# Cross-attention and feed-forward layer: context, x, mask, residual rows and output moved from SyncE's DMA queue to ScalarE's

**Profile.** The page is one execution under the profiler, slowest core; times in us unless marked ns, Lnnn a source line. Parts: engine busy times, 40 slices in busy tenths (PEclk is TensorE's granted clock), DMA queues, the critical chain, the costliest instruction groups (busy, mean ns, idle before and its releaser), DMA issues.

```text
span 682.2 us, 15008 instructions
## 1 busy us (share of the span) xinstructions
PE 646.3 (95%) x5208; PEld 478.0 (70%) x5208; DVE 482.0 (71%) x1175; ACT 459.4 (67%) x1156; POOL 226.7 (33%) x455
## 2 busy tenths in 40 slices
...
DMA packets 80586, 58.68 MB, mean 86 GB/s; under 512 B 57984, under 2 KB 67968, under 8 KB 79872
## 3 DMA queue, kind: packets, MB, share of 16 engines
...
HBM read 41.85 MB, written 3.68 MB: 67 GB/s over the span
## 4 chain that ended last, share of the span: by engine, by line
PE 44%; issue 10%; DMA 9%; DVE 8%; POOL 4%; ACT 2%; SPq 1%; DVEq 0%; POOLq 0%; ACTq 0%
PE ps_ring L1068 16%; PE ps_t L1102 6%; PE ps_ring L1174 5%; PE ps_ring L1187 5%; PE ps_s L1095 4%; PE ps_t L1114 3%; DMA q_dram<-cols 2%; DMA oqT<-o_q 2%; PE ps_s L1163 2%; DMA rs_in<-row_sum 1%; PE ps_ring L1136 1%; DVE cols L841 1%; DVE probs L870 1%; DMA out<-y 1%; PE ps_ring L1061 1%
## 5 line engine op out<-in xcount | busy, mean ns | idle before, releaser
L715 ACT ACTIVATE probs<-probs,neg_max 112x375 f32<-112x375 f32 x256 | 153.7, 603 | 41.3 <-DVE neg_max L870 39.9
L870 DVE CUSTOM_DVE_ANT_0 probs<-ps_s,mask_in 112x375 f32<-112x375 f32 x256 | 130.1, 543 | 58.6 <-PE ps_s L1095 39.3
L725 ACT ACTIVATE pT<-ps_t 125x336 f32<-125x336 f32 x256 | 108.9, 444 | 61.6 <-PE ps_t L1102 60.6
L1102 PEld LDWEIGHTS ps_t<-ident,probs 112*125 112x125 f32 x768 | 109.6, 190 | 46.2 <-ACT probs L715 17.4
L1102 PE MATMUL ps_t<-ident,probs 112*125 112x112 f32 x768 | 120.0, 279 | 13.2 <-ACT pT L725 8.1
L1068 PE MATMUL ps_ring<-ctx_hi,wk_hi 128*128 128x376 f32 x256 | 90.3, 353 | 4.6 <-DVE y L897 1.9
L634 POOL TENSOR_TENSOR ctx_lo<-ctx_in,ctx_hi 128x376 fp32r<-128x376 f32 x60 | 63.6, 1071 | 75.5 <-ACT ctx_hi L693 68.6
L1068 PE MATMUL ps_ring<-ctx_hi,wk_lo 128*128 128x376 f32 x256 | 85.5, 334 | 0.0
L1068 PE MATMUL ps_ring<-ctx_lo,wk_hi 128*128 128x376 f32 x256 | 85.4, 334 | 0.0
L1068 PE MATMUL ps_ring<-wv_hi,ctx_hi 128*125 128x512 f32 x192 | 80.1, 417 | 0.7 <-DVE wv_lo L763 0.7
L1068 PE MATMUL ps_ring<-wv_lo,ctx_hi 128*125 128x512 f32 x192 | 76.9, 401 | 0.0
...
## 6 DMA issues: line engine op xcount, KB each, us to landing
...
```

Of the source, the lines that this page charges most:

```text
L715: nc.scalar.activation(probs[:, hd % SP_RING, :], probs[:, hd % SP_RING, :], ACT.Exp, scale=-1.0, bias=neg_max[:, b % 2, hd:hd + 1], accum ...
L725: nc.scalar.activation(pT[0:LR, hd % PT_RING, :], att_bank("T", b, hd)[0:LR, 0:LC * N], ACT.Copy).then_inc(pT_s, 1)
L870: nc.vector.tensor_tensor_reduce(out=probs[:, hd % SP_RING, :], in0=ps_s[hd % HG][0:N, 0:L], in1=mask_in[:, b % 2, :], scale=-1.0, scalar= ...
L1102: last = nc.tensor.transpose(bank[0:LR, lc * N:(lc + 1) * N], probs[:, hd % SP_RING, lc * LR:(lc + 1) * LR], ident[0:N, 0:N])
```

**Starting point.**

- median of 2 runs: 684.38 us (684.11 to 684.66)
- the profiled execution: 684.54 us
- its span in the trace: 682.2 us
- granted TensorE clock, mean: 0.985
- read from HBM, written: 41.85 MB, 3.68 MB
- DMA issues of the five kinds the diff moves: context 32, x 16, mask 16, residual rows 14, output 14

**Computes.**

```python
def w8a8(x, w, b):                       # rows of x and of w rounded to 127 levels
    qx, sx = dyn_quant(x); qw, sw = quant_weight(w)
    return einsum('bnc,oc->bno', qx, qw) * (sx * sw[:, 0]) + b
def xattn(x, cond, mask):
    q = w8a8(x, wq, bq); k = cond @ wk.T + bk; v = cond @ wv.T + bv      # 16 heads of 32
    return w8a8(softmax(q @ k.T / sqrt(32) + mask) @ v, wo, bo)
x = x + xattn(layernorm(x), ctx, mask)
# ffn: rows of x and of gelu(...) rounded row by row, W1 and W2 with one scale each
x = x + quant_linear(gelu(quant_linear(layernorm(x), W1, B1)), W2, B2)
```

**Modification.** The units that load a context half, x, the mask and the residual rows, and the unit that stores the output (named `down` in SyncE's list, `store` in ScalarE's), are issued by ScalarE (`act.dma_start`) in place of SyncE (`sp.dma_start`). Sizes, buffers and semaphores stay. The weights, the transposes and the small moves stay with SyncE. All five lists of units are written anew; the starts and ends of some of them stand here, each in one piece.

```diff
 SP_UNITS = """
-load_wq 0.0 load_wk 0.0 prepare 0.0 ctx_load 0.0 prepare 0.1 load_col 0.0 prepare 0.2 ctx_load 0.1 load_wk 0.1 x_load 0.0 prepare
-0.3 load_wo 0.0 load_wv 0.0 load_col 0.1 prepare 0.6 load_wv 0.1 w_load 0.0 ctx_load 1.0 1.1 w_load 0.1 x_load 1.0 xs_out 0.0
...
+load_col 0.0 load_wk 0.0 load_col 0.1 load_wk 0.1 load_wq 0.0 load_wv 0.0 0.1 load_row 0.0 load_wo 0.0 prepare 0.0 0.1 0.2 0.3
+xs_out 0.0 load_row 0.1 prepare 0.6 w_load 0.0 x_T 0.0 w_load 0.1 xs_in 0.0 w_load 0.2 0.3 prepare 0.8 xs_out 1.0 xs_in 1.0 x_T
...
 ACT_UNITS = """
-split 0.0 0.1 w_hi 0.0 split 0.2 0.3 w_hi 0.1 k 0.0 w_hi 0.2 0.3 k 0.1 0.2 w_evac 0.0 0.1 0.2 split 1.0 1.1 1.2 w_evac 0.3 split
...
+ctx_load 0.0 0.1 x_load 0.0 split 0.0 0.1 0.2 0.3 w_hi 0.0 0.1 ctx_load 1.0 x_load 1.0 ctx_load 1.1 w_hi 0.2 k 0.0 xres_load 0.0 k
+0.1 w_hi 0.3 split 1.0 k 0.2 0.3 w_evac 0.0 0.1 0.2 split 1.1 w_evac 0.3 split 1.2 ctx_load 2.0 mask_load 0.0 v 0.0 split 1.3 v
...
+15.2 T 15.13 gelu 12.3 T 15.14 15.15 PV 15.3 h_quant 12.0 store 11.3 gelu 13.0 13.1 13.2 13.3 store 12.3 h_quant 13.0 store 13.3
...
 PE_UNITS = """
-warm 0.0 0.1 0.2 0.3 0.4 0.5 0.6 0.7 0.8 0.9 0.10 0.11 0.12 k 0.0 0.1 0.2 w_T 0.0 warm 0.13 w_T 0.1 0.2 warm 0.14 w_T 0.3 k 0.3 v
...
+warm 0.0 0.1 0.2 0.3 0.4 0.5 0.6 0.7 0.8 k 0.0 warm 0.9 k 0.1 0.2 0.3 warm 0.10 w_T 0.0 0.1 warm 0.11 w_T 0.2 warm 0.12 w_T 0.3 v
...
@@ -464,10 +465,6 @@
 
         @block.sync
         def _(sp):
-            def load_ctx(b, i):
-                sp.dma_start(ctx_in[:, 2 * i:2 * i + 2, 0:L], ctxT[b, 2 * i * P:2 * (i + 1) * P, :].rearrange("(k p) l -> p k l", p=P)
-                             ).then_inc(ctx_in_s[i], 16)
-
             def load_half(stage, w, n, i):
 
                 sp.dma_start(stage[:, i * F // 2:(i + 1) * F // 2].rearrange("p (k n) -> p k n", k=KC // 2),
@@ -520,20 +517,6 @@
                     sp.wait_ge(w_quant, 8)
                     sp.dma_start(b1_row[:, :], b1.partition_broadcast(P)).then_inc(b1_in, 16)
 
-            def x_load(b, i):
-                wait_for(sp, x_norm_s, b)
-                sp.dma_start(x_in[:], x[b]).then_inc(x_in_s, 16)
-
-            def ctx_load(b, i):
-                if b >= 1:
-                    sp.wait_ge(ctx_lo_s, 4 * (b - 1) + 2 * i + 2)
-                    sp.wait_ge(ctx_hi_s, 4 * (b - 1) + 2 * i + 2)
-                load_ctx(b, i)
-
-            def mask_load(b, i):
-                wait_for(sp, masked, 16 * (b - 1))
-                sp.dma_start(mask_in[:, b % 2, :], mask[b]).then_inc(mask_in_s[b % 2], 16)
-
             def xs_out(b, i):
                 sp.wait_ge(x_s_s, b + 1)
                 wait_for(sp, xs_in_s, 16 * (b - 1))
@@ -556,10 +539,6 @@
                     wait_for(sp, r_sum_s, t - 1)
                     sp.dma_start(rs_in[at:at + n, t % 2, :], row_sum[r:r + n, b % 2, :]).then_inc(rs_in_s[t % 2], 16)
 
-            def xres_load(t, i):
-                wait_for(sp, y_s_s, t)
-                sp.dma_start(xres[:], x_rows[t * P:(t + 1) * P, :]).then_inc(xres_in, 16)
-
             def o_T(t, i):
                 sp.wait_ge(o_quant_s, t + 1)
                 wait_for(sp, op_pe, t)
@@ -575,14 +554,10 @@
                 wait_for(sp, down_pe, t)
                 sp.dma_start(hT[:, 8 * i:8 * i + 8, :], h_q[:, i * F // 2:(i + 1) * F // 2], transpose=True).then_inc(hT_s, 16)
 
-            def down(t, i):
-                sp.wait_ge(out_s, t + 1)
-                sp.dma_start(out_rows[t * P:(t + 1) * P, :], y[t % 2]).then_inc(stored[t % 2], 16)
-
             units = {"load_wk": load_wk, "load_wv": load_wv, "load_wq": load_wq, "load_wo": load_wo, "load_col": load_col,
-                     "load_row": load_row, "w_load": w_load, "prepare": prepare, "x_load": x_load, "ctx_load": ctx_load, "mask_load": mask_load,
-                     "xs_out": xs_out, "xs_in": xs_in, "x_T": x_T, "r_move": r_move, "xres_load": xres_load, "o_T": o_T,
-                     "y_T": y_T, "h_T": h_T, "down": down}
+                     "load_row": load_row, "w_load": w_load, "prepare": prepare,
+                     "xs_out": xs_out, "xs_in": xs_in, "x_T": x_T, "r_move": r_move, "o_T": o_T,
+                     "y_T": y_T, "h_T": h_T}
             run(sp, units, SP_UNITS)
             for n in range(2):
                 sp.wait_ge(stored[n], 16 * (TILES // 2))
@@ -747,7 +722,34 @@
                 wait_for(act, hT_s, 32 * t)
                 nc.scalar.activation(h_q[:, F // 2:F], rows, ACT.Identity, bias=round_down[:]).then_inc(h_quant_s, 1)
 
-            units = {"w_hi": w_hi_half, "w_evac": w_evac, "so": so, "split": split_hi, "k": k, "v": v, "S": S, "T": T, "PV": PV, "gelu": gelu,
+            def load_ctx(b, i):
+                act.dma_start(ctx_in[:, 2 * i:2 * i + 2, 0:L], ctxT[b, 2 * i * P:2 * (i + 1) * P, :].rearrange("(k p) l -> p k l", p=P)
+                             ).then_inc(ctx_in_s[i], 16)
+
+            def x_load(b, i):
+                wait_for(act, x_norm_s, b)
+                act.dma_start(x_in[:], x[b]).then_inc(x_in_s, 16)
+
+            def ctx_load(b, i):
+                if b >= 1:
+                    act.wait_ge(ctx_lo_s, 4 * (b - 1) + 2 * i + 2)
+                    act.wait_ge(ctx_hi_s, 4 * (b - 1) + 2 * i + 2)
+                load_ctx(b, i)
+
+            def mask_load(b, i):
+                wait_for(act, masked, 16 * (b - 1))
+                act.dma_start(mask_in[:, b % 2, :], mask[b]).then_inc(mask_in_s[b % 2], 16)
+
+            def xres_load(t, i):
+                wait_for(act, y_s_s, t)
+                act.dma_start(xres[:], x_rows[t * P:(t + 1) * P, :]).then_inc(xres_in, 16)
+
+            def store(t, i):
+                act.wait_ge(out_s, t + 1)
+                act.dma_start(out_rows[t * P:(t + 1) * P, :], y[t % 2]).then_inc(stored[t % 2], 16)
+
+            units = {"x_load": x_load, "ctx_load": ctx_load, "mask_load": mask_load, "xres_load": xres_load, "store": store,
+                     "w_hi": w_hi_half, "w_evac": w_evac, "so": so, "split": split_hi, "k": k, "v": v, "S": S, "T": T, "PV": PV, "gelu": gelu,
                      "h_quant": h_quant}
             run(act, units, ACT_UNITS)
```

More of the change, by code:

```diff
@@ L43 @@
[L43 to L54, removed]
@@ L59 @@
+xs_out 14.0 xs_in 14.0 h_T 9.0 9.1 y_T 10.0 r_move 13.0 h_T 10.0 o_T 11.0 h_T 10.1 xs_out 15.0 xs_in 15.0 x_T 15.0 y_T 11.0 r_move
+14.0 h_T 11.0 11.1 o_T 12.0 y_T 12.0 r_move 15.0 h_T 12.0 12.1
 """
 POOL_UNITS = """
-x_norm 0.0 split 1.0 x_quant 0.0 split 1.1 1.2 1.3 x_norm 1.0 split 2.0 q 0.0 x_quant 1.0 split 2.1 2.2 residual 0.0 split 2.3
-x_norm 2.0 q 1.0 split 3.0 x_quant 2.0 split 3.1 x_norm 3.0 split 3.2 3.3 q 2.0 x_quant 3.0 split 4.0 y_norm 0.0 split 4.1 4.2
-x_norm 4.0 q 3.0 split 4.3 x_quant 4.0 residual 1.0 y_quant 0.0 y_norm 1.0 x_norm 5.0 q 4.0 split 5.0 x_quant 5.0 residual 2.0
@@ L64 @@
[L64 to L71, removed]
@@ L72 @@
-12.0 q 15.0 y_norm 12.0 y_quant 12.0 residual 13.0 y_quant 13.0
+x_norm 0.0 x_quant 0.0 split 1.0 1.1 1.2 x_norm 1.0 split 1.3 q 0.0 split 2.0 x_quant 1.0 split 2.1 2.2 2.3 q 1.0 x_norm 2.0 split
+3.0 3.1 x_quant 2.0 residual 0.0 split 3.2 x_norm 3.0 split 3.3 q 2.0 x_quant 3.0 split 4.0 y_norm 0.0 x_norm 4.0 split 4.1 q 3.0
+split 4.2 4.3 y_quant 0.0 x_quant 4.0 residual 1.0 split 5.0 y_norm 1.0 x_norm 5.0 split 5.1 q 4.0 residual 2.0 split 5.2 5.3
+x_quant 5.0 split 6.0 6.1 y_norm 2.0 x_norm 6.0 split 6.2 y_quant 1.0 residual 3.0 split 6.3 q 5.0 y_quant 2.0 x_quant 6.0 split
@@ new lines @@
+7.0 x_norm 7.0 y_norm 3.0 split 7.1 7.2 residual 4.0 q 6.0 split 7.3 x_quant 7.0 y_quant 3.0 split 8.0 8.1 8.2 x_norm 8.0 y_norm
+4.0 y_quant 4.0 q 7.0 split 8.3 x_quant 8.0 residual 5.0 split 9.0 y_norm 5.0 split 9.1 9.2 x_norm 9.0 q 8.0 y_quant 5.0 x_quant
+9.0 residual 6.0 split 9.3 y_norm 6.0 x_norm 10.0 split 10.0 10.1 10.2 10.3 q 9.0 y_quant 6.0 residual 7.0 x_quant 10.0 split 11.0
+x_norm 11.0 split 11.1 11.2 q 10.0 split 11.3 x_quant 11.0 split 12.0 12.1 y_norm 7.0 y_quant 7.0 x_norm 12.0 q 11.0 residual 8.0
@@ L73 @@
+x_quant 12.0 split 12.2 12.3 13.0 13.1 y_norm 8.0 split 13.2 13.3 x_norm 13.0 q 12.0 y_quant 8.0 split 14.0 residual 9.0 x_quant
+13.0 split 14.1 14.2 y_norm 9.0 split 14.3 x_norm 14.0 q 13.0 y_quant 9.0 x_quant 14.0 split 15.0 15.1 residual 10.0 y_norm 10.0
+y_quant 10.0 split 15.2 15.3 x_norm 15.0 q 14.0 x_quant 15.0 residual 11.0 y_norm 11.0 y_quant 11.0 residual 12.0 q 15.0 y_norm
+12.0 y_quant 12.0 residual 13.0 y_quant 13.0
 """
 ACT_UNITS = """
-split 0.0 0.1 w_hi 0.0 split 0.2 0.3 w_hi 0.1 k 0.0 w_hi 0.2 0.3 k 0.1 0.2 w_evac 0.0 0.1 0.2 split 1.0 1.1 1.2 w_evac 0.3 split
@@ L76 @@
[L76 to L95, removed]
@@ L96 @@
-gelu 5.2 PV 7.2 7.3 v 9.0 gelu 5.3 S 8.0 k 8.3 v 9.1 T 8.0 S 8.1 h_quant 5.0 S 8.2 8.3 v 9.2 S 8.4 8.5 T 8.1 split 10.0 T 8.2
-split 10.1 k 9.0 S 8.6 8.7 T 8.3 k 9.1 T 8.4 8.5 S 8.8 split 10.2 T 8.6 8.7 k 9.2 S 8.9 8.10 8.11 PV 8.0 S 8.12 split 10.3 T 8.8 S
```

(46 more changed lines are left out.)

177 lines of the change are left out of this document (91 added, 86 removed).

**Effect.** The edit saved 3.5% of the run time.

| | before | after |
|---|---|---|
| median | 683.89 us (10 runs, 678.88 to 688.30) | 659.32 us (11 runs, 657.98 to 662.84) |
| span of the profiled execution | 682.2 us | 657.6 us |
| TensorE busy, idle in the span | 646.3, 35.9 us | 639.0, 18.6 us |
| granted TensorE clock, mean | 0.985 | 1.000 |

The ratio is 0.9651, 95% interval 0.9616 to 0.9686: 3.5% faster. The span is 24.6 us shorter. TensorE's idle time gives 17.3 us of that and its busy time 7.3 us.

The account below looks back on a forecast made before the run. It took TensorE, busy 646.3 of 682.2 us, as the bound, with 35.9 us idle. Its sum was 684.4 - 3 (transposes) - 2.5 (start) + 6 (ScalarE waits), about 685 us, range 673 to 699 us.

Parts of the forecast that it names:

- the move of 92 issues: On ScalarE: 32 context, 16 x, 16 mask, 14 residual and 14 output issues, adding about 43 us, most of it hidden.
- fewer warm-up matmuls: At the start of TensorE's list: 9 warm units before the first real matmul instead of 13, part of 2 to 3 us.
- TensorE's waits that carried their name: TensorE's idle time behind DMA, 4.1 us for oqT and 1.4 us for hT; about half, 3 us, was to go.
- the 8.1 us for pT and 4.7 us for probs: TensorE's waits for ScalarE's products, 12.8 us, taken to grow by half, 6 us, as issues stand between exponentials and evacuations.
- the sum's terms for waits: In TensorE's waits: 3 us less for oqT and hT, 6 us more for pT and probs.
- The bound that the prediction set: On TensorE: no order of transfers wins more than its 35.9 us idle plus what warm-up matmuls hide at the start.
- ScalarE's issue time: 92 issues at 0.47 us add about 43 us to ScalarE, making 502 us or 74% of the span, below TensorE.
- later pair: Two context issues on SyncE, said to hold it 4.26 us together, beside 0.47 us for one issue.
- the wait that was feared: In ScalarE's in-order list: issues' waits stop exponentials and evacuations; 6 us expected, 18 us at 0.2 us per issue, giving 703.
- The start: Before the first real matmul at 15.74 us: fewer warm units and earlier key weights gain 2 to 3 us, partly lost again.

**Why the prediction was wrong.**

It forecast no change (685 us, 673 to 699); the kernel became 3.5% faster, 683.9 to 659.3 us.

- **What made it faster.** The new order of the units did it, not the new queue. With the new lists and SyncE as the only issuer the kernel took 0.970 of the time before (0.961 to 0.978; 0.978 against the eight fastest runs before on that chip); with the old lists and ScalarE as issuer it took 1.018 (1.013 to 1.022). The prediction weighed the move of 92 issues from SyncE to ScalarE term by term and took the lists of units, all five of them written anew, only at the start, as fewer warm-up matmuls. That is the step that failed: it put the new lists at nothing behind the start, and they were what made the kernel faster.
- **What the old order lost.** Sixteen times the kernel writes 112 scales to DRAM in pieces of 4 bytes. Transfers issued after such a write land late: a 1 MB weight load took 14.1 us (median of its kind 5.3), half a context 9.5 us (4.1) and a transpose 7.0 us (2.6). And SyncE's list stood for 70.8 us in all at the read-backs that wait for these writes; with the new lists it stood for 40.3 us (SyncE as the only issuer) and 53.1 us (the changed kernel). Replacing the pieces by one row of 448 bytes, with the old lists and the old queue, brought the kernel to 0.968 of its time (0.961 to 0.975), 656.02 us; the changed kernel with the same replacement came to 656.21 us on the same chip. So without the small writes old and new order are equal, and the gain is that the new order works through what those writes hold up. It still has them: 214 packets of 2 KB or less took over 1.2 us, against 248.
- **What could be removed was sized too small.** The prediction credited transfers only with TensorE's waits that carried their name, 4.1 us for the transposes oqT and 1.4 us for hT, and counted on 3 us, since SyncE had fewer issues in front of them. With the old lists and ScalarE as issuer these two waits were 5.1 and 2.0 us, no less. It took the 8.1 us for pT and 4.7 us for probs, the transposed and the plain exponentials, as ScalarE's own, and let them grow by 6 us. Most of them were the far ends of late transfers: the 5.0 us for pT up to 101.5 us waited for an exponential, that for VectorE, and VectorE for the W2 loads (6.2 and 1.8 us idle); the 3.1 us for probs up to 203.3 us waited for a half of the context that SyncE issued late. The 2.5 us for pT at 422.2 us were no transfer: VectorE's xn, the normalised rows of x, took 3.07 us beside GpSimd in place of 0.55. In the changed kernel the waits for pT and probs are 1.1 and 2.6 us. TensorE's idle time fell by 17.3 us, from 35.9 to 18.6 us, where the sum's terms for waits came to a rise of 3.
- **The clock had no term.** Four stalls of 2.5 to 5.0 us were each followed by 3.2 to 6.1 us of work at the half clock, 1.2 GHz in place of 2.4; the mean granted clock was 0.985 before and 1.000 after. TensorE's busy time fell by 7.3 us, with four warm-up matmuls less. The bound that the prediction set, the idle time of 35.9 us, left that out: in this trace each long stall cost its length and part of what followed. Not every one does: in the kernel with two writes moved, stalls of 2.4 and 2.7 us were not followed by the half clock.
- **ScalarE's issue time was sized well, its effect was not.** 43 us were estimated for the 92 issues, and they took 39.4 us by the trace. (The "later pair" of 4.26 us that the prediction set beside its 0.47 us is two issues of 0.37 us each, with a wait between them.) In the changed order nothing shows of it: both issuers give the same time within the intervals (0.965 and 0.970). In the old order the move made the kernel slower by 1.8% (1.3 to 2.2%), but not by the wait that was feared: TensorE's waits for pT and probs came to 12.4 us there, where the trace before has 12.8. Which wait it lost by is not shown.
- **The start.** Expected were 2 to 3 us, part of it lost again. The first real matmul came 3.7 us earlier (12.07 for 15.74 us), and by the end of the first batch's exponentials all of it was lost (77.3 and 77.4 us).

Which entries of the five lists do the work is shown only in part. Putting one write behind a weight load in the old list made the kernel no faster (1.010 of the time before): the load landed sooner, but the read-back that waits for the write was issued 9.7 us after it and held SyncE's list until then, and the next load came late in its place. Putting a second write behind a transpose as well removed a stall of 3.3 us and brought the kernel back to 1.0015, 0.9% less. In the changed kernel the transposes of x stand further ahead of their use, a median of 18.0 us from issue to the first matmul for 9.9 us before (shortest 9.3 for 4.6), and the residual rows 15.2 us for 5.8 from issue to GpSimd's addition (shortest 2.7 for 2.8). That this lead, or the shorter hold of SyncE's list, is what absorbs the late landings fits their length, but neither was tried by itself.
